# Wavelet pyramid on a group norm, float32: where ACT issues the stores, and an order of its own for the tail

### Which function is being tuned?

```python
def wavelet_pyramid(x):                         # 3 levels
    k1 = [0.25, 0.5, 0.25];  K = outer(k1, k1)
    result = x
    for level in range(3):
        sh, sw = H // 2**level, W // 2**level
        approx = conv2d(result[:, :, :sh, :sw], K, padding='SAME')   # every channel by itself
        result[:, :, :sh//2, :sw//2] = approx[:, :, ::2, ::2]
    return result

def gn(v, G=16, eps=1e-5):                      # groups of 2 channels
    g = v.reshape(B, 16, 2, H, W)
    return (g - mean(g)) / sqrt(var(g) + eps)   # over 2 x 512 x 512 elements

x = normal((8, 32, 512, 512), float32)
return x + wavelet_pyramid(gn(x))
```

### Which lines change?

ACT's store of group u-2 moves from the end of step u to the place directly behind the squares of group u. The two steps of the tail are written out: the last two groups are stored in halves (f = 1 is the bottom half of both channels, f = 0 the top half), the bottom halves behind their scaling. PE does level 2 of group 127 ahead of level 3 of group 126, and DVE adds level 1 of group 127 ahead of the corner of group 126. SP waits for two stores instead of one on the last two slots.

```diff
--- before.py
+++ after.py
@@ -34,6 +34,7 @@
 
     x_dram = groups(x).rearrange("(l k) p h n -> l k p h n", k=SLOTS)
     out_dram = groups(out).rearrange("(l k) p h n -> l k p h n", k=SLOTS)
+    out_half = groups(out).rearrange("(l k) p (c f) n -> l k f p c n", k=SLOTS, f=HALVES)
 
     with ExitStack() as ctx:
         def sb(name, shape, dt=F32):
@@ -146,8 +147,9 @@
                 for slot in range(SLOTS):
                     load(lap, slot)
 
+
             for slot in range(SLOTS):
-                sp.wait_ge(x_stored[slot], 16 * LAPS)
+                sp.wait_ge(x_stored[slot], 16 * (LAPS + (slot >= SLOTS - LAG_L3)))
 
         @block.gpsimd
         def _(pool):
@@ -324,8 +326,10 @@
             with dve.Fori(1, LAPS) as lap:
                 for u in range(SLOTS):
                     step(lap, u)
-            for lap, u in TAIL:
-                step(lap, u)
+            rstd(G, -1)
+            add_level1(G, -1)
+            add_corner(G, -2)
+            add_corner(G, -1)
 
         @block.tensor
         def _(pe):
@@ -413,8 +417,9 @@
             with pe.Fori(1, LAPS) as lap:
                 for u in range(SLOTS):
                     step(lap, u)
-            for lap, u in TAIL:
-                step(lap, u)
+            level2(G, -1)
+            level3(G, -2)
+            level3(G, -1)
 
         @block.scalar
         def _(act):
@@ -481,11 +486,23 @@
                 act.wait_ge(l2_added, n + 1)
                 nc.scalar.dma_start(out_dram[lap + back, slot], whole(slot)).then_inc(x_stored[slot], 16)
 
+
+            def store_half(lap, k, f):
+                n = lap * SLOTS + k
+                slot, back = k % SLOTS, k // SLOTS
+                act.wait_ge(scaled, n + 1)
+                if f == 0:
+                    act.wait_ge(l1_added, n + 1)
+                    act.wait_ge(l2_added, n + 1)
+                nc.scalar.dma_start(out_half[lap + back, slot, f], half_of(slot, f)).then_inc(x_stored[slot], 16)
+
             def step(lap, u):
                 base = lap * SLOTS
                 make, done = exists(base, u), exists(base, u - LAG)
                 if make:
                     moments(base, u)
+                if exists(base, u - LAG_L3):
+                    store(lap, u - LAG_L3)
                 if done:
                     scale_beside(base, u - LAG)
                 if make:
@@ -494,16 +511,19 @@
                 if done:
                     scale_bottom(base, u - LAG)
                     evacuate2(base, u - LAG)
-                if exists(base, u - LAG_L3):
-                    store(lap, u - LAG_L3)
 
             for lap, u in HEAD:
                 step(lap, u)
             with act.Fori(1, LAPS) as lap:
                 for u in range(SLOTS):
                     step(lap, u)
-            for lap, u in TAIL:
-                step(lap, u)
+            store_half(LAPS, -2, 1)
+            scale_beside(G, -1)
+            scale_bottom(G, -1)
+            store_half(LAPS, -1, 1)
+            evacuate2(G, -1)
+            store_half(LAPS, -2, 0)
+            store_half(LAPS, -1, 0)
 
 
 def kernel(x):
```

### Where does the old version spend its time?

One profiled execution on the slowest core, in us unless ns is written; L12 is line 12 of the kernel. 1 busy time (PEld: TensorE's weight loads), 2 busy tenths in 40 slices (PEclk: granted clock), 3 DMA queues, 4 the chain that ended last, 5 costly groups with the idle time before them and its releaser, 6 DMA issues.

```text
span 1304.0 us, 19101 instructions
## 1 busy us (share of the span) xinstructions
PE 1227.1 (94%) x5632; PEld 700.1 (54%) x5632; DVE 1100.6 (84%) x1536; ACT 1139.1 (87%) x1282; POOL 599.7 (46%) x1316
## 2 busy tenths in 40 slices
PE   5999999999999999999999999999999999999995
PEld 2555555555555555555555555555555555555553
DVE  5888888888888888888888888888888888888883
ACT  4999999999999999888888888888888888888885
POOL 3433334334334334545554555545554555455552
PEclk9999999999999999999999999999999999999998
DMA  9999999999999999999999999999999999999997
GB/s 376 351 394 413 420 421 421 421 421 421 421 421 421 421 421 421 421 421 421 421 421 421 421 413 417 418 418 414 417 415 416 418 415 414 417 417 416 414 419 283
DMA packets 135180, 537.03 MB, mean 412 GB/s; under 512 B 4096, under 2 KB 4096, under 8 KB 135168
## 3 DMA queue, kind: packets, MB, share of 16 engines
q1 hardware_dynamic: 67584, 268.44, 50.9%
q10 hardware_dynamic: 67584, 268.44, 50.2%
HBM read 268.44 MB, written 268.44 MB: 412 GB/s over the span
## 4 chain that ended last, share of the span: by engine, by line
DMA 47%; PE 30%; ACT 13%; issue 5%; DVE 3%; ACTq 1%; DVEq 0%
DMA y_dram<-xs 30%; DMA xs<-x_dram 17%; ACT xs L473 8%; PE l_ps L366 5%; PE l_ps L358 5%; PE l_ps L357 4%; PE l_ps L361 4%; PE l_ps L363 4%; ACT l L446 3%; DVE h L309 3%; PE l_ps L394 2%; PE var_ps L373 1%; ACTq L482 1%; PE l_ps L395 1%; PE l_ps L396 1%
## 5 line engine op out<-in xcount | busy, mean ns | idle before, releaser
L247 POOL TENSOR_TENSOR l<-l,col_fix 128x4 f32<-128x4 f32 x128 | 183.3, 1432 | 642.5 <-ACT l L446 642.5
L434 ACT ACTIVATE squares<-xs,negm 128x4096 bf16<-128x4096 f32 x128 | 474.9, 3710 | 4.2
L303 DVE SCALAR_TENSOR_TENSOR h<-xs 128x2048 f32<-128x2048 f32 x128 | 293.6, 2294 | 103.1 <-DMA xs<-x_dram 101.5
L309 DVE SCALAR_TENSOR_TENSOR h<-xs,h 128x2040 f32<-128x2040 f32 x128 | 291.5, 2277 | 0.0
L473 ACT ACTIVATE xs<-xs,negmr,r_plus 128x2048 f32<-128x2048 f32 x128 | 267.9, 2093 | 0.0
L290 DVE SCALAR_TENSOR_TENSOR xs<-l_ps,r,xs 64x256 f32<-64x256 f32 x256 | 123.0, 481 | 73.9 <-PE l_ps L397 72.0
L315 DVE SCALAR_TENSOR_TENSOR a<-h 128x1024 f32<-128x1024 f32 x128 | 157.4, 1229 | 4.4
L468 ACT ACTIVATE xs<-xs,negmr,r_plus 128x1024 f32<-128x1024 f32 x128 | 157.0, 1227 | 0.2 <-issue 0.2
L445 ACT ACTIVATE l<-l_ps,negm_e 128x512 f32<-128x512 f32 x128 | 88.0, 688 | 69.1 <-PE l_ps L366 69.0
L359 PE MATMUL l_ps<-h,w_prev 128*64 128x512 f32 x256 | 139.0, 625 | 0.0
L358 PE MATMUL l_ps<-h,w_even 128*64 128x512 f32 x256 | 139.0, 625 | 0.0
(11 more groups left out here) (83 smaller groups left out, 2270.7 us busy)
## 6 DMA issues: line engine op xcount, KB each, us to landing
xs<-x_dram SPq DMA_DIRECT2D x128, 2048.0 KB, 16.4
y_dram<-xs ACTq DMA_DIRECT2D x128, 2048.0 KB, 29.7
```

The costliest lines, as they stand in the source:

```text
L247: nc.gpsimd.tensor_tensor(col, col, col_fix[:, b], ALU.add).then_inc(l1_fixed, 1)
L303: nc.vector.scalar_tensor_tensor(h1[:, b], v[:, :, 0:W:2], 2.0, v[:, :, 1:W:2], ALU.mult, ALU.add).then_inc(h1_part, 1)
L309: nc.vector.scalar_tensor_tensor(h1[:, b, :, 1:W1], v[:, :, 1:W - 2:2], 1.0, h1[:, b, :, 1:W1], ALU.mult, ALU.add, accum_out=hsum[:, b:b + ...
L434: nc.scalar.activation(squares[:], xs[:, u % SLOTS, :], ACT.Square, bias=negm[:, b:b + 1], accum_out=sumsq[:, b:b + 1]).then_inc(sumsq_rea ...
```

### How long did it take before?

| | before |
|---|---|
| time, median of 3 runs | 1303.97 us (1303.92 to 1306.16) |
| profiled execution | 1306.31 us, span 1304.0 us |
| busy: PE, ACT, DVE, POOL | 1227.1, 1139.1, 1100.6, 599.7 us |
| read and written | 268.44 MB + 268.44 MB, mean 412 GB/s |
| load, issue to landing (median) | 16.4 us |
| store, issue to landing (median) | 29.7 us |
| granted TensorE clock | 0.995 |

### What was predicted before the run?

The prediction took the transfers, at 421 GB/s, and not an engine to bound the kernel. 1304 less 4 us (opening) and 5 us (end) gave 1295 us, 8 times in 10 between 1290.5 and 1299.5.

### Faster or slower?

New time over old: 0.9941, so faster.

| | before | after |
|---|---|---|
| time, median of 6 runs each | 1305.25 us (1303.92 to 1306.26) | 1297.54 us (1296.58 to 1298.64) |
| ratio | | 0.9941, 95% interval 0.9931 to 0.9952 |
| span of the profiled execution | 1304.0 us | 1296.6 us |

The change takes 7.7 us off.

A forecast was written before the change was run, and what follows sets the result against it.

The forecast's parts named there:

- What bounds the kernel: Whole kernel: transfers, not an engine, bound it; 537.03 MB at 421 GB/s take 1275.6 us, some 28 of 1304 us lost.
- The opening's share: Opening, 42 to 78 us: the first store goes at about 38.5 us, later ones fill holes; 4 of 7 us saved.
- The tail's share: Last two groups: bottom halves go at about 1286.5 and 1290 us, so the end comes about 5 us sooner.
- The middle worth nothing: Full middle: an earlier store only stands longer in a full queue, worth nothing.
- The way to a slower kernel: Store's issue, 0.38 us, before the variance's root lengthens steps, plus a wait for the corner: about 1308 us; slower: 0.04.

### Why the forecast held although its sum did not

The forecast was 1295 us, from 1304, and 1297.54 us were measured, from 1305.25. That the store moved up helps in the opening was right. The sum was not: it had 4 us from the opening and 5 us from the tail, and the runs show all of the 7.7 us from the moved store and none from the tail. The total came near by luck, since one term was too small and the other too large.

**What bounds the kernel: half right.** The forecast took the transfers' mean rate, 421 GB/s over all 16 shares, as the limit, and counted every stretch below it as loss (of which the opening's 7.0 us, that it called the larger, are less than the 10.7 us of the last 33 us). The limit is one share of the sixteen. Every transfer is counted in 16 landings, one for each sixteenth of it. For the stores of the kernel before, 15 of them come within 5 us, and the last comes 4 us after these at group 40 and 16.3 us after them at group 80. This late share went from group 40 to group 120 at 10.10 us per group, then to the end without a pause: the last seven stores had their last landings 4.9 to 5.1 us apart, which is the time of one transfer. From group 40 to 64 the other shares' stores advanced by 9.79 us per group, their loads, each of which waits for a whole store, by 10.11: together 9.95 us for a load and a store, which is also what 421 GB/s gives (4.19 MB in 9.96 us). So the late share is some 1.5% slower than the others. The Trainium skill (DMA: Bandwidth & Descriptors, "Latency and other measured facts") says that DMA engines 7 and 15 are usually slower than the others in traces, with a cause, called a best guess, that belongs to transfers issued by GpSimd. Here SP and ACT issue all transfers, and one landing is late, not two; which engine it was no run here shows. In the section "iDMA fabric — 4 AXI ports for 8 engines, asymmetric across TPBs" the same page says, within an explanation that it calls unconfirmed, that a bulk load runs at the pace of its slowest engine. The landings agree with that.

**The main cause.** The 7.7 us come from ACT issuing the store 6.5 us earlier in the opening, where the transfers otherwise stand idle. The kernel's end is the work of the late share, 128 times 10.1 us or 1293 us, plus the time in which it had nothing to do: by this count 11 us of the 1304.0 us span before, 4 us of the 1296.6 after. Between the start and the last stores it had nothing to do only in the opening: the first store was issued at 43.39 us, the eighth load had its last landing at 45.5 us, that store at 50.5, and the ninth load, which waited for it, only at 60.3, 9.8 us later for 5 us of transfer. From 48.75 to 58.5 us the rate was 116, 335 and 267 GB/s in slices of 3.25 us; with the first store at 36.89 us it was 421, 391 and 358. From 33 to 130 us it went from 386 to 414 GB/s. With the store early in the first 24 steps alone and late in the other 104 the kernel took 1298.78 us against 1305.64 before; with it late in the first 24 and early in the other 104 it took 1304.51. With the store moved in all steps and the tail left alone it took 1297.9. That the early store counts in the opening is shown by these runs; that one and the same share is late in every transfer is inferred from its landings.

**The opening's share: right mechanism, size too small.** 4 us were forecast of 7.0 us lost. The moved store alone brought 7.7 us. The late share was ahead of its old self by 5.4 us at group 40 and by 7.2 us at group 120, nearly the whole gain; how the 1.8 us between the two arose is not shown. The store had also moved further than forecast, 6.5 us instead of 4.9: ACT's queue issued the store 2.2 us after the squares started, 0.25 us after DVE had ended the corner, the last thing that this store waits for. "Behind the squares" in the program is not behind their end.

**The tail's share: wrong, 5 us forecast, 0 measured.** With the tail's order and the halves alone the kernel took 1305.58 us, ratio 0.9999 (0.9990 to 1.0008); on top of the moved store they took it from 1297.9 to 1297.54 us, within the noise. The step that failed was that the last two stores, issued from 1290.16 us on, end the kernel alone, and that the store of group 125 ends nothing (issued at 1285.71 us before the change). In fact the transfers run at some 405 GB/s from 1287 to 1302 us, 15 us for three stores of 5 us each, so the store of group 125 is the head of the queue and issuing halves sooner behind it gains nothing. The profile of the kernel before showed that, had its rate been read from 1285 us on and not the mean of the last 33 us. The late share, too, had its last seven stores back to back, so that it could not end sooner. After the change the store of group 125 goes at 1273.34 and leaves gaps, but then the late share ends the kernel: the last half store, 1.05 MB or 2.5 us of transfer, took 8.9 us from its issue at 1287.21 us to its last landing at 1296.15, the last 3 us of it at 25 GB/s, one sixteenth of the full rate.

**The middle worth nothing: right.** It was argued from a full queue, and the queue shows it. The store's time from issue to landing in the kernel before (min/median/max us), first for 100 to 200 us, then for 600 to 700 us:

```profile
DMA to landing us min/median/max: 13.6/16.2/17.6
```

```profile
DMA to landing us min/median/max: 29.8/30.0/30.0
```

In the kernel after, from 600 to 700 us:

```profile
DMA to landing us min/median/max: 34.8/36.0/37.9
```

So nearly all of the 6.5 us by which a store is issued earlier is spent in the queue again. The rise from 415 to 421 GB/s between 760 and 1000 us was worth about 1 us at most: with the store late in the first 24 steps alone that stretch ran at 421 as well, and the kernel took 1304.51 us. It is the 15 punctual shares that run ahead for longer. From group 80 to 96 the stores' 15th landing advanced by 9.81 us per group in that kernel and by 10.09 before; the 16th advanced by 10.10 and 10.09.

**The way to a slower kernel: did not come.** The store's issue between the squares and the variance's root did not lengthen the engines' step: after the change the last squares start 9.68 us apart (1261.44 and 1271.12 us), and they did so in the opening before (73.21 and 82.89 us). Nor did ACT wait for the corner at the store, which was issued while the squares still ran.

### What carries over to other kernels?

When transfers bound a kernel, look at how each one lands and not only at the mean rate: if one landing of 16 falls behind steadily, that share is likely the bound, and then only time in which it is idle can be won, which is mostly the opening before the first stores. A mean rate below its peak late in the kernel may be the punctual shares waiting, and lifting it wins nothing. Before an order is changed for the tail, count the transfers that already stand back to back in front of the end.

### What was not expected of the hardware?

- In the kernels before and after, one share of each transfer was 16 to 24 us behind the other 15 from group 80 to group 120, and needed 10.1 us for 2 x 131 KB where they needed about 9.95. The profile's share of 1.02 and 421 GB/s hide it; the stores' time to landing, 16.2 us at 100 to 200 us and 30.0 at 600 to 700 us, is its trace.
- ACT issued a DMA 2.2 us into a 3.7 us activation that stands ahead of it in the program.
- With one sixteenth of the partitions left out of the transfers, the kernel took 1323.4 us (the last eight left out) and 1328.1 us (the first eight), against 1306.02 for the kernel before with all of them. The cause is open.
